# Source numbers as 16-bit rows spread by a transfer, and more tiles by product in shorter rings, in three edge stages of a graph network kernel

**Profile.** The page is one execution under the profiler, slowest core; times in us unless marked ns, Lnnn a source line. Parts: engine busy times, 40 slices in busy tenths (PEclk is TensorE's granted clock), DMA queues, the critical chain, the costliest instruction groups (busy, mean ns, idle before and its releaser), DMA issues. The chain is left out here.

```text
span 4547.6 us, 118014 instructions
## 1 busy us (share of the span) xinstructions
PE 3718.7 (82%) x33436; PEld 3266.1 (72%) x33436; DVE 3371.4 (74%) x10023; ACT 1731.6 (38%) x5964; POOL 2808.4 (62%) x2947
## 2 busy tenths in 40 slices
PE   2888888888595777777768889898879888888877
PEld 1677767777594666666657888888858888888777
DVE  5788888888756777767737778777657777777565
ACT  0555555555213444444322333333323333333220
POOL 0777777777003777777717777777717777777500
PEclk9999999999697999999959999999959999999879
DMA  1111111111002333333324444444322322222100
GB/s 29 37 35 35 35 35 35 35 35 30 8 2 58 98 99 100 99 95 99 101 54 128 125 124 133 123 129 127 114 73 86 88 85 85 86 85 86 51 1 9
DMA packets 397961, 328.77 MB, mean 72 GB/s; under 512 B 189467, under 2 KB 347474, under 8 KB 397796
## 3 DMA queue, kind: packets, MB, share of 16 engines
q1 hardware_dynamic: 301322, 182.28, 13.9%
q0 software_dynamic: 93440, 143.92, 12.7%
q10 hardware_dynamic: 3034, 0.56, 0.1%
HBM read 251.73 MB, written 74.75 MB: 72 GB/s over the span
## 5 line engine op out<-in xcount | busy, mean ns | idle before, releaser
L575 POOL DMA_INDIRECT s_rows<-table,s_index x808 | 773.5, 957 | 246.9 <-issue 217.0
L1076 PE MATMUL ps_p<-parts,adj 128*128 128x192 bf16 (+1 forms) x3750 | 334.2, 249 | 67.1 <-DVE parts L1154 64.4
L1076 PEld LDWEIGHTS ps_p<-parts,adj 128*128 128x128 fp8e4 x3750 | 321.1, 118 | 80.1 <-issue 41.0
L696 ACT ACTIVATE s_away<-iota_p,src_neg 128x128 f16<-128x128 f16 x808 | 255.3, 386 | 0.0
L758 PE MATMUL ps_counts<-s_ohkey,s_ohsrc 128*128 128x500 f16 x808 | 214.2, 389 | 40.6 <-issue 40.1
L604 DVE TENSOR_SCALAR s_ohkey<-iota_key,s_key 128x500 f16<-128x500 f16 x808 | 243.3, 362 | 0.0
L740 PE MATMUL ps_turned<-iota_key,iota_p 128*128 128x256 f16 x1212 | 178.3, 287 | 37.4 <-PEq L134 37.4
L625 DVE TENSOR_TENSOR adj<-adj,ps_counts 128x500 f32 x202 | 134.0, 664 | 53.0 <-issue 52.1
L740 PEld LDWEIGHTS ps_turned<-iota_key,iota_p 128*128 128x128 f16 x1212 | 124.6, 103 | 54.5 <-issue 37.6
L716 ACT ACTIVATE s_mdiag<-stack_id,s_mcol 80x20 f32<-80x20 f32 x202 | 62.6, 310 | 212.6 <-DVE s_mcol L631 211.1
L1399 POOL DMA_INDIRECT e_rows0B<-src_table,e_index0B x104 | 99.8, 960 | 70.5 <-ACT e_index3B L1522 39.1
(11 more groups left out here) (1017 smaller groups left out, 13800.1 us busy)
## 6 DMA issues: line engine op xcount, KB each, us to landing
s_rows<-table,s_index POOLq DMA_INDIRECT x808
adj<-turned_counts SPq DMA_DIRECT2D x25, 400.0 KB
s_ea<-in_edge_attr_dram SPq DMA_DIRECT2D x201, 32.0 KB
e_ea0A<-in_edge_attr_dram SPq DMA_DIRECT2D x29, 128.0 KB
e_ea1A<-in_edge_attr_dram SPq DMA_DIRECT2D x29, 128.0 KB
e_ea2A<-in_edge_attr_dram SPq DMA_DIRECT2D x29, 128.0 KB
e_ea3A<-in_edge_attr_dram SPq DMA_DIRECT2D x29, 128.0 KB
e_ea4A<-in_edge_attr_dram SPq DMA_DIRECT2D x29, 128.0 KB
```

The lines of the kernel that those rows point to most:

```text
L575: pool.indirect_dma_start(rows[q][:, j, :], None, table0, bass.IndirectOffsetOnAxis(ap=index[q][:, j:j + 1], axis=0)).then_inc(rows_in[q], 16)
L696: ins = act.activation(away[q][:, j, :], G.iota_p[:, :], ACT.Abs, bias=G.src_neg[:, bass.ds(t, 1), j])
L1076: ins = pe.matmul(ps[n % NPS][:, 0:n_cols], weights[:, b, m * P:(m + 1) * P], parts[(k - 1) % 2][:, b, 0:n_cols], start=(b == 0), stop=(b ...
```

**Timings so far.**

| | us |
|---|---|
| median of 3 runs | 4562.31 (4559.87 to 4562.45) |
| the profiled execution | 4549.42, span 4547.6 |
| TensorE busy (matmul) | 3718.7 (82%) |
| VectorE busy | 3371.4 (74%) |
| GpSimd busy | 2808.4 (62%) |
| ScalarE busy | 1731.6 (38%) |

**Reference program.**

```python
for l in range(num_layers):          # 3: the edge stages A, B and C of the kernel
    m = jnp.concatenate([x[src], edge_attr], axis=-1) @ msg_W[l] + msg_b[l]
    m = jax.nn.relu(m)
    aggr = jax.ops.segment_sum(m, dst, num_segments=n) * inv_cnt
    h = jnp.concatenate([aggr, x], axis=-1) @ agg_W[l] + agg_b[l]
    x = _l2norm(jax.nn.relu(h))
    if l < num_layers - 1:
        e = jnp.concatenate([x[src], x[dst], edge_attr], axis=-1) @ edge_W[l] + edge_b[l]
        edge_attr = jax.nn.relu(e)
```

**Patch.**

- In the first stage the source numbers, less 1,600, are also written as float16 rows of 512 to a table in DRAM. In the edge stages a transfer brings the row of the next tile by product to all 128 partitions (`src_row`), once the compares of the last round are done, and the compares read it there. The four matmuls, the copies into `src_now` and the buffer `ps_src` go.
- Stage A takes R = 4 for 7 and B and C take R = 6 for 8, so that 50 tiles for 28, and 33 for 25, are made by product; all rings are as short. In B and C the compares and matmuls lie in the first 4 of 6 turns, for 5 of 8.
- The count matrix is still turned in 25 rounds; a round now has 4 turns of up to 7 blocks, for 7 turns of up to 4. The loop behind them runs the rest of stage A without that step.
- ScalarE evacuates the turned picked rows late in its turn in B and C, for first.

```diff
@@ -34,6 +34,9 @@
         self.TF = e // CH
         self.TR = e - self.TF * CH
         self.NW = -(-n // W)
+        self.late = False
+        self.half = self.NP // 2
+        assert self.half <= 2048
...
+def pipeline(eng, n, stages, ring=4, windows=None, stop=None, S=None):
+
+    lead = 1 + -(-max(lag for lag, _ in stages) // ring)
+    lead = max(lead, 2)
...
...
+    def rounds(first, last):
+        with eng.Fori(first, last) as i:
+            for q0 in range(ring):
+                turn(i, q0)
+    last = (n - 1) // ring
+    for t in range(lead * ring):
         turn(t // ring, t % ring)
-    with eng.Fori(2, last) as i:
-        for q0 in range(ring):
-            turn(i, q0)
+    if stop:
+        rounds(lead, stop)
+        for t in range(ring * stop, ring * min(stop + lead, last)):
+            turn(t // ring, t % ring)
+        if stop + lead < last:
+            S.late = True
+            rounds(stop + lead, last)
+            S.late = False
+    else:
+        rounds(lead, last)
     for t in range(ring * last, n + max(lag for lag, _ in stages)):
         turn(t // ring, t % ring)
...
@@ -160,11 +172,13 @@
...
+        rows_h = sb("rows_h", [P, TB, J, P], F16)
...
-                sp.wait_ge(x_clear, 2)
+                sp.wait_ge(x_clear, 1)
...
+                sp.wait_ge(halved, TB)
+                for b in range(TB):
+                    rows = min(P, S.T - b * P)
+                    sp.dma_start(G.src_rows[b * P:b * P + rows, :],
+                                 rows_h[0:rows, b, :, :].rearrange("t j p -> t (j p)")).then_inc(rows_out, 16)
                 sp.wait_ge(x_in, 32)
+                sp.wait_ge(rows_out, 16 * TB)
...
-                pool.iota(G.node_number[:, :], [[P, S.NB]], base=0, channel_multiplier=1, allow_small_or_imprecise_dtypes=True).then_inc(iotas, 1)
+                pool.iota(G.node_number[:, :], [[P, S.NB]], base=-S.half, channel_multiplier=1, allow_small_or_imprecise_dtypes=True).then_inc(iotas, 1)
...
+
+                for b in range(TB):
+                    dve.tensor_scalar(rows_h[:, b, :, :], rows_f[:, 0, b, :].rearrange("t (p j) -> t j p", j=J),
+                                      -float(S.half), None, ALU.add).then_inc(halved, 1)
...
@@ -1246,7 +1269,7 @@
...
-        R = 7 if counts else 8 if mixed else 6
+        R = 4 if counts else 6 if mixed else 6
...
@@ -1278,42 +1301,47 @@
...
-            ps_src, ps_g = pb("ps_src"), [pb(f"ps_g{k}") for k in (0, 1)]
-            src_now = sb("e_src_now", [P, J], F32)
-            src_taken, src_ready, hot_ok, picked, collected = (sem("e_" + n) for n in ("src_taken", "src_ready", "hot_ok", "picked", "collected"))
+            ps_g = [pb(f"ps_g{k}") for k in (0, 1)]
+            hot_ok, picked, collected = (sem("e_" + n) for n in ("hot_ok", "picked", "collected"))
...
-            LAST, BUSY = TURNS - 1, 5
+            LAST, BUSY = TURNS - 1, min(TURNS - 2, 5)
...
+        products = parts is not None or mixed is not None
+        if products:
+            src_row = sb("e_src_row", [P, CH], F16)
+            row_in, rows_asked = sem("e_row_in"), sem("e_rows_asked")
+            last_compare = lambda i: (BUSY if mixed else R) * i
+            assert S.T % R != 0
         if counts:
             adj, turned_dram = counts
-            assert 4 * R >= S.NB and S.NB * R + 6 <= S.T
-            wide = three(lambda q: sb(f"e_wide{q}", [P, 4, P], BF16))
-            turned_u8 = ring(lambda q: sb(f"e_turned{q}", [P, 4 * P], mybir.dt.uint8))
-            ps_c = pb("ps_c")
+            PERC = -(-S.NB // R)
+            assert S.NB * R + 6 <= S.T
+            wide = three(lambda q: sb(f"e_wide{q}", [P, PERC, P], BF16))
+            turned_u8 = ring(lambda q: sb(f"e_turned{q}", [P, PERC * P], mybir.dt.uint8))
+            ps_c = ctx.enter_context(nc.psum_tensor("ps_c" + tag, [P, -(-PERC // 4) * 512], F32))
             widened, counts_turned, counts_ok, storing, widening = (sem("e_" + n) for n in ("widened", "c_turned", "c_ok", "storing", "widening"))
             counts_out = ring(lambda q: sem(f"e_c_out{q}_"))
-            group = lambda q: (4 * q, min(4 * q + 4, S.NB))
-            unturned = lambda t: not (isinstance(t, int) and t >= S.NB * R)
+            group = lambda q: (PERC * q, min(PERC * q + PERC, S.NB))
+            unturned = lambda t: not (S.late or isinstance(t, int) and t >= S.NB * R)
...
-            assert S.NB * S.NP % CHUNKS == 0
+            CHUNK = -(-S.NB * S.NP // CHUNKS)
...
+                def load_source_row(t, q, i):
+                    if q == R - 3 and not absent(t, q):
+                        if later(t, R):
+                            sp.wait_ge(hot_ok, last_compare(i))
+                            sp.sem_inc(rows_asked, 1)
+                        row = G.src_rows[bass.ds(t + 2, 1), :]
+                        sp.dma_start(src_row[:, :], bass.AP(row.tensor, row.offset, [[0, P], list(row.ap[-1])])).then_inc(row_in, 16)
+
...
                     if q == 0:
-                        dve.wait_ge(src_ready, i + 1)
+                        dve.wait_ge(row_in, 16 * (i + 1))
...
-                        ins = dve.tensor_scalar(hot[b][:, :, :].rearrange("p j e -> p (j e)"), ps_src[:, :], G.node_number[:, b:b + 1], None, ALU.is_equal)
+                        ins = dve.tensor_scalar(hot[b][:, :, :].rearrange("p j e -> p (j e)"), src_row[:, :], G.node_number[:, b:b + 1], None, ALU.is_equal)
...
                     if q == 0:
-                        dve.wait_ge(src_ready, i + 1)
+                        dve.wait_ge(row_in, 16 * (i + 1))
...
-                        ins = dve.tensor_scalar(place[b][:, :, :].rearrange("p j e -> p (j e)"), ps_src[:, :], G.node_number[:, b:b + 1], None, ALU.is_equal)
+                        ins = dve.tensor_scalar(place[b][:, :, :].rearrange("p j e -> p (j e)"), src_row[:, :], G.node_number[:, b:b + 1], None, ALU.is_equal)
...
                 def take_index(t, q, i):
-                    if by_product(q) and parts is not None:
-                        act.copy(index[q][:, :], G.src_i[:, bass.ds(t * J, J)]).then_inc(index_ok, 1)
-                    if (parts is not None or mixed) and isinstance(t, int) and t == 0:
-                        act.copy(src_now[:, :], G.src_f[:, LAST, :]).then_inc(src_taken, 1)
-                    if mixed and q == BUSY and not (isinstance(t, int) and t - q + LAST + TURNS >= S.T):
-                        act.wait_ge(src_ready, i + 1)
-                        act.sem_inc(indexing, 1)
-                        act.copy(src_now[:, :], G.src_f[:, bass.ds(t + (LAST - BUSY + TURNS), 1), :].rearrange("p o j -> p (o j)")).then_inc(src_taken, 1)
-                    if by_product(q) and parts is not None:
-                        if not (isinstance(t, int) and t + R >= S.T):
-                            act.wait_ge(src_ready, i + 1)
-                            act.sem_inc(indexing, 1)
-                            act.copy(src_now[:, :], G.src_f[:, bass.ds(t + R, 1), :].rearrange("p o j -> p (o j)")).then_inc(src_taken, 1)
-                        return
...
-                pipeline(act, S.T, ([(2, evacuate_picked)] if mixed else []) + [(0, take_index)] + halves(stages + [(message_at, relu_message)], lead) +
-                         ([(4, widen_counts), (6, keep_counts)] if counts else []), TURNS, stop=stop)
+                pipeline(act, S.T, [(0, take_index)] + halves(stages + [(message_at, relu_message)], lead) +
+                         ([(2, evacuate_picked)] if mixed else []) + ([(4, widen_counts), (6, keep_counts)] if counts else []), TURNS, stop=stop, S=S)
...
-                def spread_sources():
-                    for j in range(J):
-                        ins = pe.matmul(ps_src[:, j * P:(j + 1) * P], src_now[:, j:j + 1].broadcast_to([P, P]), G.ident[:, :], start=True, stop=True)
-                    ins.then_inc(src_ready, 1)
-
-                def sources(t, q, i):
-
-                    if isinstance(t, int) and t == 0:
-                        pe.wait_ge(src_taken, 1)
-                        spread_sources()
-                    if q == LAST and not (isinstance(t, int) and t + R >= S.T):
-                        pe.wait_ge(hot_ok, t + 1)
-                        pe.wait_ge(src_taken, i + 2)
-                        spread_sources()
```

More of the change, by code:

```diff
@@ L42, in later @@
     return not (isinstance(t, int) and t < ring)
-def pipeline(eng, n, stages, ring=4, windows=None, stop=None):
+def pipeline(eng, n, stages, ring=4, windows=None, stop=None, S=None):
+    lead = 1 + -(-max(lag for lag, _ in stages) // ring)
+    lead = max(lead, 2)
     def turn(i, q0):
@@ L64, in turn @@
                 step(ring * i + (q0 - lag), q, i + borrow)
-    last = stop or (n - 1) // ring
-    for t in range(2 * ring):
-        turn(t // ring, t % ring)
-    with eng.Fori(2, last) as i:
-        for q0 in range(ring):
-            turn(i, q0)
+    def rounds(first, last):
[4 more added lines that the diff above has]
+    for t in range(lead * ring):
```

(29 more changed lines are left out.)

**After the run.** Change in run time: +12.8%.

| | us |
|---|---|
| before, median of 4 runs | 4562.38 (4559.87 to 4567.49) |
| after, median of 4 runs | 5149.74 (5141.93 to 5153.89) |
| ratio | 1.1284, 95% interval 1.1264 to 1.1303 |

The change makes the kernel 587 us slower. The page of the changed kernel: busy time, the span in 40 slices, and three of its groups (line, engine, operation, count | busy us, mean ns of one | idle before).

A forecast was written before the change was run, and what follows sets the result against it. Gathers were taken to pace the edge stages, with TensorE near its limit. Minus 40 us in A, minus 20 each in B and C, and about 5 us added for the table rows gave minus 75: 4487 us, range 4410 to 4620.

The forecast's parts named there:

- the forecast for A of 17.4 us a round with some waits: Stage A: TensorE needs 17.4 us for each of 25 count-turning rounds; 823 us without waits, 840 with some, minus 40.
- 14.9: Stage A after the count turning: TensorE needs 14.9 us a round of four, against 15.2 us of gathers.
- the waits were guessed at 17 us for the stage: Stage A: 823 us summed without waits, taken as 840 us with some.
- 1.26 us a gather as a constant: Stages A and B: gathers, one in 1.26 us, set the pace; at that pace A's 608 gathers take 769 us.
- the shorter compare as pure gain: VectorE: compares fall from about 0.75 to about 0.37 us, so 50 x 25 take less than 28 x 25 did.
- The way to the other side that the forecast named: TensorE can't pass 90% busy: A about 906 us, B and C 958 each, about 4,700 us; slower had 0.19.
- TensorE's work in B: Stages B and C: TensorE needs 25.6 us a round of six, gathers 25.3 us; both at their limit.

**Why the prediction was wrong.**

The forecast was 4487 us, 75 us faster; the kernel took 5149.74 us for 4562.38, 587 us slower. It has three causes: ScalarE's chain with TensorE in stage A (206 us), gathers held up by the new fast compares in B and C (98 and 85 us, beyond what fewer gathers give back), and a request that is queued too late in B (87 us). About 100 us more are lost in A.

**1. ScalarE's order of work in stage A, 206 us.** The change cuts the turns of a round from 7 to 4 but turns the same count blocks in it, so ScalarE widens 7 blocks (1.80 us) and evacuates 7 (0.91 us) in a turn. TensorE's turning waits for that evacuation, ScalarE's next evacuation of features waits for TensorE, and a turn becomes one chain of both engines: 29.0 us a round of four, TensorE 71% busy at a granted clock of 0.82. With the blocks evacuated one turn earlier, and nothing else changed, stage A took 983 us for 1189 and the kernel 4937.55 us. The step that failed is the forecast for A of 17.4 us a round with some waits: the work was summed, about right (with the blocks evacuated earlier a round took 20.2 us, of which TensorE was busy for 83.0%: 16.8 us for the 17.4 forecast; where no counts are turned, 81.4% of 18.8 us: 15.3 for 14.9), and the waits were guessed at 17 us for the stage. Nor did the sum foresee that the clock would fall with the waits: at the granted clock of 0.82 TensorE's work of a round took 20.5 us. By an estimate from these figures about 95 of the 206 us are the clock. The trace of the kernel before showed such waits: TensorE's count turning waited for ScalarE's evacuation there too, 12.2 us in a group of 184 matmuls, 4 to a tile. It cost nothing there, since the gathers were slower still.

**2. Fast compares hold up GpSimd, most of what B and C lose otherwise.** The forecast took 1.26 us a gather as a constant, and the shorter compare as pure gain. The compare did fall, from 0.74 to 0.34 us. But in B and C a gather that meets a burst of six or seven compares from SBUF often takes 1.8 to 2.8 us for 0.95. With the rings and the deal of the kernel before, the kernel took 4697.12 us with compares from SBUF and 4554.96 us with compares from a float32 copy in PSUM, which take twice as long: 142 us from the compare alone, and with those from PSUM a ratio to the kernel before of 0.9994 (0.9982 to 1.0006). At the new deal (rings of 4 and 6, more tiles by product), stage C shows it by the sum (not by a run): 676 gathers at 1.25 us are 845 us, and 139 us of holding up make 984; it took 985, and 900 before. The Trainium skill, "SBUF — State Buffer", section "Who interferes with whom", says that a VectorE operation in a two-port mode takes the port pair that it shares with GpSimd for the whole instruction, and that the other is blocked, not slowed. The trace agrees that the gather is blocked, but for longer than one instruction: a gather of 2.39 us for 0.95 ended 0.13 us behind the last of six compares. That the port pair is what GpSimd waits for is the page's account. The runs show that the float16 compare from SBUF holds gathers up and that the float32 one from PSUM doesn't, and don't separate the place of the operand, its type and the time of the compare.

The length of the burst doesn't decide it. In stage A of the changed kernel the bursts have six or seven compares too, and 197 of the 246 gathers that ran beside one took 1.1 us or less. What goes with it in the traces is how long VectorE had worked in front of the burst without an idle gap (of 0.1 us or more). Over the five kernels with compares from SBUF, that is the changed one and four variants of it, where it had worked for less than 0.8 us, 12 of 1,357 gathers beside a burst took over 1.1 us; where longer, 1,147 of 1,796. No run changed this alone, and why it should matter stays open.

**3. The request for the row stands too late in SyncE's queue in stage B, 87 us.** The forecast gave the new transfer no time. In B it is issued behind the store of features of a tile that is ready only when the compares want the row; VectorE waited 4.9 us in each of 28 rounds of a stretch. Asked for two turns earlier, B took 997 us for 1084 and the kernel 5063.48 us.

**What is left.** With causes 1 and 3 taken away together the kernel took 4838.62 us, 288 us above before (4550.4 us beside it). By the lengths of the stages, 97 and 108 us of these are in B and C, where the gathers were held up by 151 and 162 us (76 and 139 in the changed kernel), for 13 and 14 before, and 32 gathers fewer gave back 40 each. That holding up bounds B and C at the new deal is shown by such sums alone: in B, 845 us of free gathers and 151 of holding up make the 996 that it took. The run that was to show it doesn't: with compares from PSUM there, the gathers were held up by 9 and 8 us only, but B and C took 1103 and 1124 us, since the slower compares, dealt into four of six turns, kept VectorE from the additions that TensorE waits for, and TensorE ran at a lower granted clock (0.91 in B for 0.96). The other 95 us are in A: a round takes 19.9 us while counts are turned and 19.0 us behind that, for the 15.0 us of its 12 gathers. In the changed kernel, where it turns no counts, TensorE waits 0.6 to 0.7 us in a turn for ScalarE to evacuate its transposes, between them and the messages, and the first gather of a round waits 3.1 us for the message that frees its buffer, in the ring of four (2250 to 2600 us; us in total, times, longest):

```profile
PE ps_mA L1663 <- ACT e_featT_3A L1563: 13.9, 19, 0.7
...
POOL e_rows0A L1435 <- DVE e_msg0A L1520: 55.1, 18, 4.2
```

No run changed either, so whether the short ring or TensorE's waits cost the 95 us stays open.

**The way to the other side that the forecast named** had the right direction (about 4,700 us) and the wrong reason, that TensorE can't pass 90% busy. In C it was 94.19% busy in one stretch of 100 us. In the stretches of 100 us that lie within A it was at 70 to 82%, in B at 81 to 86%, and waited for its inputs.

**What held.** TensorE's work in B, summed from 0.089 us a product matmul and 2.8 us a tile: 82.6% of the 32.4 us of a round are 26.8 us, 25.6 forecast. The transfer of rows instead of four matmuls costs nothing by itself: with the rings and the deal of the kernel before and compares from PSUM no difference was measured.

**What to carry to other kernels.**

When a stage is paced by one engine, the waits of the others are hidden, not small. Before giving it less to do, follow one turn of each other engine from wait to wait and sum that chain, since dealing the same work out over fewer turns lengthens every link. A faster form of an operation is to be priced by what its neighbours do beside it too: here a compare of half the time cost 142 us, since the gathers, which set the pace, waited for it.

**What the runs showed of the hardware.**

- An indirect gather of 128 rows takes 0.945 us, and the next starts 0.30 us behind its end, where VectorE doesn't hold it up.
- Beside a burst of float16 compares from SBUF to SBUF, a gather either passes in its 0.94 us, and then mostly one compare of the burst is longer (0.45 to 0.52 for 0.34 us), or it ends 0.12 or 0.82 us behind the last compare of the burst. In 100 us of stage C, 12 of the 24 gathers that met a burst took 1.95 us or more. Which it is goes with what VectorE did in front of the burst: behind less than 0.8 us of work without a gap 12 of 1,357 gathers took over 1.1 us, behind more 1,147 of 1,796. The length of the burst alone doesn't decide it: in stage A, bursts of six and seven let 197 of 246 pass.
- A float16 compare of 512 from SBUF takes 0.34 us and follows the last by 0.26; a float32 one from PSUM 0.74 and 0.66.
